# One step of a software pipeline: attention one slot sooner, and two expert groups in one slot

### What does this kernel compute?

```python
def reference(...):                      # x: (8, 1024, 128) float32
    x = x + ssm(layernorm(x), ...)       # one batch of 1024 tokens is one sequence
    x = x + moe(layernorm(x), router_w, w1, w2)
    x = x + attention(layernorm(x), Wqkv, temp, Wout, bout)
    x = x + moe(layernorm(x), router_w, w1, w2)      # the same weights again
    return x

def ssm(x, ...):                         # d_inner 256, d_state 16
    xn = layernorm(x) * ln_g + ln_b
    xi, z = split(xn @ in_w.T)
    xs = silu(causal_conv(xi, 4 taps) + conv_b)
    xp = xs @ xproj_w.T
    delta = softplus(xp[..., :1] * dt_w + dt_b)
    Bm, Cm = xp[..., 1:17], xp[..., 17:]
    h = exp(delta * A) * h + delta * Bm * xs         # along the tokens, for 256 x 16 states
    y = (sum over states of h * Cm) + xs * D
    return (y * silu(z)) @ out_w.T + x

def attention(x, ...):                   # 16 heads of 8
    w = x @ Wqkv.T
    w_normed = w / norm of w over the tokens
    Pi = softmax over heads of (sum of w_normed^2 in a head * temp)
    dots = einsum(Pi / sum over tokens of Pi, w * w)
    return (-(w * Pi) / (1 + dots)) @ Wout.T + bout

def moe(x, router_w, w1, w2):            # 8 experts, 128 -> 256 -> 128
    top2 = two largest of x @ router_w.T, weights = softmax(top2)
    out = gelu(x @ w1[e]) @ w2[e] for every expert e
    return sum over the two of weights * out
```

### Which lines change?

Attention's slots in step 7 (`i == NB - 1`, the last with a scan) move one slot forward, so that they begin in B2 and end in A2. In its stage A0 the turned norm and the projection come two units later within the slot (`later`), and its turned tile lies in `soft`, which no scan needs any more. `slot_groups` replaces `slot_group`: it gives a list of groups. Slot A3 of step 7 has FFN1's group 3 and then FFN2's group 0 of batch 5, which was in slot B0 of step 8. In step 8 the remaining three FFN2 groups move one slot forward, into B0, B1 and B2, and B3 has none. `group_order` counts the groups in their new order, and the last group on three banks is now the moved one. The lines left out replace `i, f, g` by the group's own `i1, f, g`.

```diff
@@ -280,11 +280,25 @@
             skipped = H_SIDE if s >= H_SIDE and not has(i, 1) else 0
             return rows(i, 1) * H_SIDE + rows(i, 2) * A_SIDE + (s - skipped)
 
+        def slot_groups(i, slot):
+
+            f, g = 1 if slot[0] == "B" else 0, int(slot[1])
+            if f == 1 and i == NB:
+                return [(i, 1, g + 1)] if g + 1 < GROUPS else []
+            own = [(i, f, g)] if has(i, 3 if f else 1) else []
+            return own + ([(i + 1, 1, 0)] if (i, slot) == (NB - 1, "A3") else [])
+
+        group_order = {}
+        for i in range(NB + 3):
+            for slot in SLOTS:
+                for group in slot_groups(i, slot):
+                    group_order[group] = len(group_order)
+
         def group_use(i, f, g):
 
-            return rows(i, 1) * GROUPS + rows(i, 3) * GROUPS + (g + (GROUPS if f == 0 and has(i, 3) else 0))
-
-        LAST_BESIDE = group_use(NB - 1, 0, GROUPS - 1)
+            return group_order[(i, f, g)]
+
+        LAST_BESIDE = group_use(NB, 1, 0)
 
         def bank_of(i, f, g, u):
 
@@ -314,18 +328,19 @@
 
             return rows(i, 1) + rows(i, 2) + (has(i, 1) if f else 0)
 
-        def slot_group(i, slot):
-
-            f = 1 if slot[0] == "B" else 0
-            return f, int(slot[1]), has(i, 3 if f else 1)
-
         def attention_slot(i, s):
 
-            s += 3 * (i == NB + 1)
+            s += 3 * (i == NB + 1) + (i == NB - 1)
             return SLOTS[s] if s < len(SLOTS) else None
 
+        def later(i):
+
+            return 2 if i == NB - 1 else 0
+
         def turned_tile(i, k):
 
+            if k == LN_ATT and i == NB - 1:
+                return soft[:, 0, :]
             return fnT[0 if k == LN_FFN1 or (k == LN_ATT and i == NB + 1) else 1]
 
         def steps(eng, step):
...
@@ -457,17 +472,20 @@
             def step(q, i):
                 for s, slot in enumerate(SLOTS):
                     mslot = attention_slot(i, s)
-                    f, g, experts = slot_group(i, slot)
+                    groups = slot_groups(i, slot)
                     for j in range(2):
                         if has(i, 0):
                             sum_states(i, q, 2 * s + j)
-                        if experts:
-                            add_expert(i, f, g, 2 * j)
-                            add_expert(i, f, g, 2 * j + 1)
+                        for group in groups[:1]:
+                            add_expert(*group, 2 * j)
+                            add_expert(*group, 2 * j + 1)
                         if slot == "A1" and has(i, -1):
                             add_delta(i + 1, 1 - q, j)
                         if slot == "A2" and j == 0 and has(i, -1):
                             add_delta(i + 1, 1 - q, 2)
+                    for group in groups[1:]:
+                        for v in range(GE):
+                            add_expert(*group, v)
 
             steps(pool, step)
 
...
@@ -703,10 +721,11 @@
                     prep_mid(i + 1, 1 - q, 0)
                 if slot == "A0" and p and pair == 3:
                     prep_high(i + 1, 1 - q, 1)
-                if mslot == "A0" and m and pair % 2 == 0:
-                    norm_turned(i, LN_ATT, pair // 2)
-                if mslot == "A0" and m and pair % 2 == 1:
-                    keep_w(i, pair // 2)
+                after = pair - later(i)
+                if mslot == "A0" and m and after in (0, 2):
+                    norm_turned(i, LN_ATT, after // 2)
+                if mslot == "A0" and m and after in (1, 3):
+                    keep_w(i, after // 2)
                 if mslot == "A1" and m and pair in (1, 2):
                     keep_pi(i, pair - 1)
 
...
@@ -726,9 +747,12 @@
                         nc.scalar.preload_act_table(ACT.Gelu)
                     for pair in range(4):
                         if experts:
-                            gelu(i, f, g, 2 * pair)
-                            gelu(i, f, g, 2 * pair + 1)
+                            gelu(i1, f, g, 2 * pair)
+                            gelu(i1, f, g, 2 * pair + 1)
                         among(q, i, slot, mslot, pair)
+                    if mslot == "A0":
+                        for pair in range(4, 4 + later(i)):
+                            among(q, i, slot, mslot, pair)
 
                     silus = {"B2": (1, 2), "B3": (3,), "A2": (0, 1, 2, 3)}.get(slot, ()) if p else ()
                     silu = z_silu if slot == "A2" else conv_silu
...
@@ -801,6 +825,12 @@
                     if slot == ("A3" if p else "A2") and has(i, 0):
 
                         scale_x(i, q)
+                    for group in groups[1:]:
+                        nc.scalar.preload_act_table(ACT.Gelu)
+                        for u in range(GE * FC):
+                            gelu(*group, u)
+                        for v in range(GE):
+                            weigh_expert(*group, v)
 
             steps(act, step)
 
@@ -1168,6 +1198,8 @@
                         add_attention(i, xm, 1)
                         norm_stats(a_step, xm)
                     if mslot == "B3" and m:
+                        if i == NB - 1:
+                            dve.wait_ge(side_full, side_use(i, S_TURN[LN_FFN1][TH - 1]) + 1)
                         norm(a_step, xm, i, LN_ATT)
 
             steps(dve, step)
@@ -1388,10 +1420,11 @@
                     if at == ("B2", 5):
                         logits(i, 0)
                 if m:
-                    if mslot == "A0" and unit in (0, 2):
-                        turn_normed(i, LN_ATT, unit // 2)
-                    if mslot == "A0" and unit in (1, 3):
-                        qkv(i, unit // 2)
+                    after = unit - later(i)
+                    if mslot == "A0" and after in (0, 2):
+                        turn_normed(i, LN_ATT, after // 2)
+                    if mslot == "A0" and after in (1, 3):
+                        qkv(i, after // 2)
                     if (mslot, unit) == ("A0", 7):
                         head_logits(i)
                     if mslot == "A1" and unit in (1, 2):
@@ -1431,18 +1464,20 @@
                     pe.wait_ge(head_act, TH + 2 * DH * TH)
                 for s, slot in enumerate(SLOTS):
                     mslot = attention_slot(i, s)
-                    f, g, experts = slot_group(i, slot)
+                    groups = slot_groups(i, slot)
                     for unit in range(8):
                         ahead = 8 * s + unit + AHEAD
                         uses = range(AHEAD + 1) if ahead == AHEAD else range(ahead, min(ahead + 1, BC_USES))
                         if has(i, 0):
                             for use in uses:
                                 spread(i, q, use // (2 * TH), use % (2 * TH))
-                        if experts and unit < 4:
-                            expert_in(i, f, g, 2 * unit)
-                            expert_in(i, f, g, 2 * unit + 1)
-                        if experts and unit >= 4:
-                            expert_out(i, f, g, unit - 4)
+                        for part in range(unit * len(groups), (unit + 1) * len(groups)):
+                            group, k = groups[part // 8], part % 8
+                            if k < 4:
+                                expert_in(*group, 2 * k)
+                                expert_in(*group, 2 * k + 1)
+                            else:
+                                expert_out(*group, k - 4)
                         chains(q, i, slot, mslot, unit)
 
             steps(pe, step)
```

More of the change, by code:

```diff
@@ L716, in step @@
                     mslot = attention_slot(i, s)
-                    f, g, experts = slot_group(i, slot)
+                    groups = slot_groups(i, slot)
+                    experts = len(groups) > 0
+                    i1, f, g = groups[0] if experts else (i, 0, 0)
                     if mslot == "A3" and m:
@@ L745, in step @@
                     if silus and experts:
-                        weigh_expert(i, f, g, 0)
+                        weigh_expert(i1, f, g, 0)
                     for k in silus[early:]:
@@ L777, in step @@
                             if experts:
-                                weigh_expert(i, f, g, 1)
-                                weigh_expert(i, f, g, 2)
+                                weigh_expert(i1, f, g, 1)
+                                weigh_expert(i1, f, g, 2)
                             if not silus and mslot == "A2" and m:
@@ L784, in step @@
                     if experts:
-                        weigh_expert(i, f, g, 3)
+                        weigh_expert(i1, f, g, 3)
                     if slot == "B1" and p:
```

### What did one profiled run look like?

How to read it: one execution, slowest core, us unless ns; L and a number is a source line. 1 busy time by engine, 2 the same in 40 slices (tenths; PEclk the granted TensorE clock), 3 DMA queues, 4 the chain that set the end, 5 groups by cost and what they waited for, 6 DMA issues and landing times. The chain is left out here.

```text
span 1924.2 us, 21299 instructions
## 1 busy us (share of the span) xinstructions
PE 1545.9 (80%) x7346; PEld 989.4 (51%) x7346; DVE 1551.8 (81%) x2280; ACT 1295.3 (67%) x2333; POOL 349.1 (18%) x420
## 2 busy tenths in 40 slices
PE   6364257856687899889988899879998887999998
PEld 2121033533265655556554656556565655677776
DVE  3999899889998979899898989898898999623130
ACT  3434425772487668776877768776878776776866
POOL 0001000220022112211222221212212221222222
PEclk9576567976798899899998999899998999999999
DMA  3356545784478667776778667966777776643334
GB/s 90 66 119 139 116 101 106 150 168 88 90 143 167 124 121 145 151 143 126 153 147 165 118 126 146 175 126 127 145 150 143 148 153 127 127 77 66 66 72 83
DMA packets 86698, 240.06 MB, mean 125 GB/s; under 512 B 7565, under 2 KB 34240, under 8 KB 67520
## 3 DMA queue, kind: packets, MB, share of 16 engines
q0 software_dynamic: 58320, 223.37, 61.1%
q1 hardware_dynamic: 28272, 15.34, 2.7%
HBM read 11.14 MB, written 4.19 MB: 8 GB/s over the span
## 5 line engine op out<-in xcount | busy, mean ns | idle before, releaser
L908 DVE TENSOR_TENSOR_SCAN hs<-dA,hs 128x1024 f32<-128x1024 f32 x256 | 572.5, 2278 | 4.2 <-ACT dA L561 1.2
L1310 PE MATMUL ffn_bank<-fnT,w1s 128*128 128x512 f32 x928 | 501.3, 661 | 74.4 <-ACT wout_tmp L597 44.0
L1322 PEld LDWEIGHTS ffn_bank<-w2s,hid 128*128 128x128 f32 x3328 | 418.1, 198 | 31.0 <-issue 22.0
L1322 PE MATMUL ffn_bank<-w2s,hid 128*128 128x128 f32 x3328 | 417.8, 281 | 0.0
L1270 PE MATMUL bc_bank<-bcs,sel 96*128 96x512 bf16 x512 | 224.4, 445 | 238.2 <-DVE hs L919 184.0
L605 ACT ACTIVATE hid<-ffn_bank 128x512 f32<-128x512 f32 x464 | 266.0, 598 | 145.3 <-PE ffn_bank L1310 144.3
L898 DVE TENSOR_TENSOR hs<-du,bc_bank 128x1024 f32<-128x1024 f32 x256 | 301.4, 1214 | 72.5 <-DMA ypost<-hs 48.2
L455 POOL DMA_DIRECT2D xres<-wout_tmp x256 | 240.6, 996 | 606.7 <-ACT wout_tmp L597 557.5
L1310 PEld LDWEIGHTS ffn_bank<-fnT,w1s 128*128 128x128 f32 x928 | 186.4, 210 | 291.0 <-issue 147.2
L919 DVE TENSOR_TENSOR hs<-hs,bc_bank 128x1024 f32<-128x1024 f32 x256 | 301.9, 1218 | 19.5 <-PE bc_bank L1270 15.7
L597 ACT ACTIVATE wout_tmp<-ffn_bank,wt 128x128 f32<-128x128 f32 x832 | 235.1, 382 | 88.6 <-PE ffn_bank L1322 86.3
(11 more groups left out here) (190 smaller groups left out, 1388.3 us busy)
## 6 DMA issues: line engine op xcount, KB each, us to landing
ypost<-hs POOLq DMA_DIRECT2D x128, 1024.0 KB, 7.3
xres<-wout_tmp POOLq DMA_DIRECT2D x256, 256.0 KB, 5.7
delta<-du POOLq DMA_DIRECT2D x14, 1024.0 KB, 7.8
delta<-soft POOLq DMA_DIRECT2D x7, 1024.0 KB, 12.7
piX<-in_x SPq DMA_DIRECT2D x8, 512.0 KB, 6.1
xres<-in_x SPq DMA_DIRECT2D x8, 512.0 KB, 6.0
out<-xres SPq DMA_DIRECT2D x8, 512.0 KB, 3.2
w1s<-in_w SPq DMA_DIRECT2D x1, 1024.0 KB, 6.7
```

The lines of the kernel that those rows point to most:

```text
L908: last = nc.vector.tensor_tensor_scan(h[:, dh, :], dA[(n + q) % 3][:, dh, :], h[:, dh, :], 0.0, ALU.mult, ALU.add)
L1310: nc.tensor.matmul(ffn_bank[bank][:, :], w1s[:, e, fc * P:(fc + 1) * P], fnT[f][:, th * BANK:(th + 1) * BANK], start=True, stop=True).then ...
L1322: last = nc.tensor.matmul(ffn_bank[bank][:, tb * C:(tb + 1) * C], hid[:, v, fc, tb * P:(tb + 1) * P], w2s[:, e, fc, :], start=(fc == 0), s ...
```

### What were the times without the change?

| what | us |
|---|---|
| median of three executions | 1922.72 |
| the profiled execution, by itself | 1925.91 |
| its span in the profile | 1924.2 |
| TensorE (PE) busy | 1545.9 (80%) |
| VectorE (DVE) busy | 1551.8 (81%) |
| ScalarE (ACT) busy | 1295.3 (67%) |
| mean granted TensorE clock | 0.881 of full |
| slot A3 of step 7 on PE, first expert matmul to last | 1638.40 to 1659.5 |
| slot B0 of step 8 on PE | 1659.52 to 1677.1 |
| slot B3 of step 8 on PE | 1707.80 to 1721.81 |
| top-two choice of one routing on DVE (slot B3 of step 8) | 1704.39 to 1707.65 |

### Faster or slower?

The edit cost 1.2% of the run time.

The changed kernel took 1949.20 us, the median of four executions (1946.52 to 1951.42), against 1926.24 us for the kernel before (four executions, 1919.32 to 1930.64). The ratio is 1.0117 with a 95% interval of 1.0081 to 1.0152: 23 us, or 1.2%, slower.

What follows compares the result with a forecast made beforehand. It took TensorE to bound the tail and VectorE the slots before it. B3's idle +5.3, slow clock +2 and A3's end +1 gave about +8 us: 1931 us, range 1923 to 1939 us.

Steps and rivals of the forecast that it cites:

- The tail is bound by TensorE, and moving a group into A3 takes no work away: From about 1650 us to near the end TensorE is busy without a gap; the change can win only idle time.
- The empty slot B3 costs 5.3 us idle and 1.6 to 2.4 us of slow clock: Step 8, B3: without experts to cover ScalarE's chain, TensorE idles 5.3 us at attention's norm; low clock adds 1.6 to 2.4.
- Slot A3 would start 3 to 4.4 us later, by the routing that VectorE now does ahead of it: Step 7: second routing runs on VectorE, which limits those slots, ahead of A3, so A3 starts 3 to 4.4 us later.
- Up to 5.4 us come back in A3, because the routing that blocks ScalarE leaves it: Step 7, A3: a 3.83 us GELU wait and about 1.6 us of slow clock could come back, up to 5.4 us.
- Two groups on three banks, with a second table load, cost a bubble of 1 to 3 us: Step 7, A3: two groups on three PSUM banks, with a second GELU table load, lose 1 to 3 us.

### Why was the prediction wrong?

The change made the kernel 23 us slower (1949.20 against 1926.24 us, ratio 1.0117). Its main cause is that the tail had no idle time on TensorE to fill, so that moving a group earlier won nothing, while the new order opened waits in three places: about 9 us by attention's earlier start in step 7, 5.5 us behind the two groups in slot A3, and 7.6 us in the empty slot B3 of step 8. Another 1.1 us was added inside A3. With attention's shift alone the kernel took 8.5 us more than before, with the moved groups alone 13.9 us more; together 22.4 us. The prediction was 1931 us, 8 us more than before, with a range up to 1939 us. Its direction was right, its sum too small by 15 us.

- **The tail is bound by TensorE, and moving a group into A3 takes no work away.** Right. Before, TensorE stood idle for only 1.3 us between 1650 and 1900 us. The matmul count is the same after the change, and once the last new wait is over, nothing changes until the end.
- **The empty slot B3 costs 5.3 us idle and 1.6 to 2.4 us of slow clock.** Right in mechanism and size: 5.39 us idle for attention's norm, granted clock 0.50 behind it, 7.6 us in all. With the turn of attention's norm on TensorE placed eight matmuls later, the wait was 1.97 us, the clock held, and the trace ended 5.6 us earlier.
- **Slot A3 would start 3 to 4.4 us later, by the routing that VectorE now does ahead of it.** Mis-sized: it started 9.0 us later in the whole change and 9.2 us later with the shift alone. The term counted VectorE's moved work and not the waits that the new order makes. VectorE waited 8.06 us there instead of 2.36 us, 3.39 us of it for attention's sum of squares, whose turns the change itself puts two units later within the slot. With the head weights computed behind the scan instead of ahead of it, this wait was gone and 3.1 us came back. On top, ScalarE's wait for the routing moved from A3 into A2, where TensorE now waits 3.82 us for it; by the timeline this makes up the other 2 us, and no run took it out.
- **Up to 5.4 us come back in A3, because the routing that blocks ScalarE leaves it.** This step failed. The routing was the last thing that ScalarE waited for before the change, but under it lay another cause that the prediction put at nothing: ScalarE scaled a residual for 3.20 us first, and the routing came only 1.10 us behind that. With the routing gone, the scaling began 2.0 us after A3's first matmul instead of 0.3 us, and TensorE's wait stayed at 3.82 us. It fell to 0.78 us when the scaling was moved from the end of A2 to the end of A1, and the trace then ended 3.4 us earlier.
- **Two groups on three banks, with a second table load, cost a bubble of 1 to 3 us.** Mis-sized, and by another mechanism. Between the two groups in A3 TensorE waited 0.43 us. What was missed is GpSimd's order: two adds of the first group stood behind the last state sum, which goes out only when the last scan is done. That scan is itself late, as its spread rows now come 3.7 to 4.4 us apart between two groups' matmuls instead of about 2.0 us. The second group's weighing waited 5.53 us for those two adds and TensorE 3.56 us, 5.5 us with the clock. With those adds issued ahead of the sum the wait was gone, and the trace ended 6.7 us earlier, about 1 us of which was there before slot A3.

By the traces the whole difference is 23.2 us, where the terms of the prediction give 7.6 us: 3.7 for the later start of A3, -5.4 and +2 inside it, 7.3 for B3, each the middle of its range. Of the 15.6 us missing, the start of A3 is 5.3 (9.0 less 3.7), the inside of A3 4.5 (1.1 instead of -3.4), GpSimd's queue 5.5 and B3 0.3.

### What carries over to other kernels?

Where one engine has no idle time until the end, moving its work earlier gains nothing by itself; look first for idle time where the work goes, and for the chains that the moved work had covered where it leaves. An early start must be read on every in-order queue, the DMA issuer's too: an instruction moved ahead on one engine can still depend on one that stands behind a late wait on another. And before a wait is credited to the operation that ended it, add up what the releasing engine did in the microseconds before: take that operation away, and what lay under it may hold the wait at the same length.

### What did the runs show of the hardware?

A wait on TensorE could cost more than its length: 3.56 us idle were followed by four matmuls in 3.59 us instead of 1.88 us, 5.39 us idle by a granted clock of 0.50 in the next 4 us and 0.78 in the 4 us after that, while 1.97 us idle were followed by four matmuls at the usual 1.88 us. I had not expected how much the unchanged part of the kernel varies: the profiled executions reached the first scan of step 7 at 1472.6 to 1480.6 us, more than most of the effects studied here. The four variants on one chip reached it at 1472.6 to 1475.1 us, the two on another at 1479.3 and 1480.6 us. Whether the chip is the reason, the runs don't show: the kernel before took 1926.77 us on the one and 1927.38 us on the other.
